# Exchanging the rotary halves by SBUF-to-SBUF transfers in a fused decoder layer

### What is the reference?

```python
def _rotate_half(t):
    t1, t2 = jnp.split(t, 2, axis=-1)
    return jnp.concatenate([-t2, t1], axis=-1)
...
q_r = q * cos + _rotate_half(q) * sin
k_r = k * cos + _rotate_half(k) * sin
...
scores = jnp.einsum('bhnd,bhkd->bhnk', q, k) * scale
scores = jnp.where(valid[None, None], scores, -jnp.inf)
att = jax.nn.softmax(scores, axis=-1)
...
x = _layernorm(x + _L0_attn_ref(x, ...), axis=-1)
x = _layernorm(x + _L0_xattn_ref(x, ctx_1024, ...), axis=-1)
x = _layernorm(x + _L0_ffn_ref(x, ...), axis=-1)
```

### What does the change do?

VectorE makes one sine product of all 128 partitions, in place, and then the cosine product. SyncE waits for the sine product and issues two SBUF-to-SBUF transfers of 64 partitions x 2 KB (128 KB each), which put each half on the other half's partitions in a new tile `swapped`. GpSimd waits for the cosine product and for both transfers and adds `swapped` instead of the second half of `rope`. SyncE's weight loads are put in the same order of steps, behind the transfers of q and k of that step.

```diff
@@ -77,6 +77,7 @@
         o_hi = sb("o_hi", [P, HEADS * DM], F32R)
         o_lo = sb("o_lo", [P, HEADS * DM], F32R)
         rope = sb("rope", [P, 4, PAIR])
+        swapped = sb("swapped", [P, 2, PAIR])
         qr = sb("qr", [P, 2, PAIR])
         kr = sb("kr", [P, 2, PAIR])
         masked = sb("masked", [P, 2, SW])
...
@@ -310,25 +313,42 @@
             sp.dma_start(lora_b[:, :], lora_bT).then_inc(ffn_in, 16)
             sp.dma_start(tri[:, :], below).then_inc(ffn_in, 16)
             load(QK_H0, 1, 1)
-            load(QK_H1, 1, 1)
-            load(WV, 1, 1)
+
+            def swap_halves(it, slot, crossed, half_swapped, n):
+                h = HD // 2
+                wait(sp, crossed, it, slot, 1, 1)
+                sp.dma_start(swapped[0:h, n // 2, :], rope[h:HD, n + 1, :]).then_inc(half_swapped, 16)
+                sp.dma_start(swapped[h:HD, n // 2, :], rope[0:h, n + 1, :]).then_inc(half_swapped, 16)
+
+            def step(it, slot):
+                swap_halves(it, slot, q_crossed, q_swapped, 0)
+                swap_halves(it, slot, k_crossed, k_swapped, 2)
+                n = it * 2 + (slot + 3) // 2
+                if not isinstance(it, int):
+                    load((slot + 1) % 2, n, n - GROUPS * loop_half[0])
+                elif n < 2 * GROUPS:
+                    load((slot + 1) % 2, n, n % GROUPS)
+                v = it * 2 + (slot // 2 + 1)
+                if not isinstance(it, int) and loop_half[0] == 0 or isinstance(it, int) and v < GROUPS:
+                    load((WV, WO)[slot % 2], v, v)
+
+            step(0, 0)
             sp.wait_ge(mix_ready, BATCH)
             sp.dma_start(x_second, x_T[:, :, PAIR:2 * PAIR]).then_inc(xT2_in, 16)
-            load(QK_H0, 2, 2)
-            load(WO, 1, 1)
-            with sp.Fori(2, GROUPS - 1) as n:
-                load(QK_H1, n, n)
-                load(WV, n, n)
-                load(QK_H0, n + 1, n + 1)
-                load(WO, n, n)
-            load(QK_H1, GROUPS - 1, GROUPS - 1)
-            load(WV, GROUPS - 1, GROUPS - 1)
-            load(QK_H0, GROUPS, 0)
-            load(WO, GROUPS - 1, GROUPS - 1)
-            with sp.Fori(0, GROUPS - 1) as g:
-                load(QK_H1, g + GROUPS, g)
-                load(QK_H0, g + (GROUPS + 1), g + 1)
-            load(QK_H1, 2 * GROUPS - 1, GROUPS - 1)
+            for slot in range(1, SLOTS):
+                step(0, slot)
+            loop_half[0] = 0
+            with sp.Fori(1, PASS - 1) as it:
+                for slot in range(SLOTS):
+                    step(it, slot)
+            for slot in range(SLOTS):
+                step(PASS - 1, slot)
+            loop_half[0] = 1
+            with sp.Fori(PASS, 2 * PASS - 1) as it:
+                for slot in range(SLOTS):
+                    step(it, slot)
+            for slot in range(SLOTS):
+                step(LAST_IT, slot)
             for part, done, count in ((B0, x3_done, 2), (B1, x3_done_act, 2), (T4, x3_done_act, 3),
                                       (T5, x3_done_act, 4), (T6, x3_done, 3), (T7, x3_done, 4)):
                 sp.wait_ge(done, count)
@@ -656,19 +676,17 @@
         @block.vector
         def _(dve):
             def q_scale(it, slot):
-                rotate(it, slot, q_ready, q_rotated, bank_q, 0).then_inc(q_scaled, 1)
+                rotate(it, slot, q_ready, q_rotated, bank_q, 0, q_crossed, q_scaled)
 
             def k_scale(it, slot):
-                rotate(it, slot, k_ready, k_rotated, bank_k, 2).then_inc(k_scaled, 1)
-
-            def rotate(it, slot, ready, rotated, src, n):
+                rotate(it, slot, k_ready, k_rotated, bank_k, 2, k_crossed, k_scaled)
+
+            def rotate(it, slot, ready, rotated, src, n, crossed, scaled):
 
                 wait(dve, ready, it, slot, 1, 1)
                 wait(dve, rotated, it, slot, 1, 0)
-                h = HD // 2
-                dve.tensor_tensor(rope[:, n, :], src[:, :], cosT[:, :], ALU.mult)
-                dve.tensor_tensor(rope[0:h, n + 1, :], src[h:HD, :], sinT[h:HD, :], ALU.mult)
-                return dve.tensor_tensor(rope[h:HD, n + 1, :], src[0:h, :], sinT[0:h, :], ALU.mult)
+                dve.tensor_tensor(rope[:, n + 1, :], src[:, :], sinT[:, :], ALU.mult).then_inc(crossed, 1)
+                dve.tensor_tensor(rope[:, n, :], src[:, :], cosT[:, :], ALU.mult).then_inc(scaled, 1)
 
             def mask_and_max(it, slot):
                 for b in range(2):
@@ -1086,10 +1104,11 @@
                                    weight_part(piece, it, slot, 0).bitcast(F32),
                                    ALU.subtract).then_inc(lo_done[piece], 1)
 
-            def rotate(it, slot, scaled, n, dst, rotated):
+            def rotate(it, slot, scaled, half_swapped, n, dst, rotated):
                 wait(pool, scaled, it, slot, 1, 1)
+                wait(pool, half_swapped, it, slot, 32, 32)
                 wait(pool, scores_ready, it, slot, 2, -2)
-                pool.tensor_tensor(dst[:, slot % 2, :], rope[:, n, :], rope[:, n + 1, :],
+                pool.tensor_tensor(dst[:, slot % 2, :], rope[:, n, :], swapped[:, n // 2, :],
                                    ALU.add).then_inc(rotated, 1)
 
             def step(it, slot):
@@ -1098,8 +1117,8 @@
                     weight_low(ahead[1] % 2, *ahead)
                 if half_of(it) == 0:
                     weight_low((WV, WO)[slot % 2], it, slot)
-                rotate(it, slot, q_scaled, 0, qr, q_rotated)
-                rotate(it, slot, k_scaled, 2, kr, k_rotated)
+                rotate(it, slot, q_scaled, q_swapped, 0, qr, q_rotated)
+                rotate(it, slot, k_scaled, k_swapped, 2, kr, k_rotated)
                 if first(it) and slot == 2:
                     pool.wait_ge(xhi_done, 2)
                     pool.tensor_tensor(x_lo[:, :, PAIR:2 * PAIR], x_second,
```

More of the change, by code:

```diff
@@ L192, in build @@
             sem(n) for n in ("q_scaled", "k_scaled", "q_rotated", "k_rotated"))
+        q_crossed, k_crossed, q_swapped, k_swapped = (
+            sem(n) for n in ("q_crossed", "k_crossed", "q_swapped", "k_swapped"))
         scores_ready, masked_done, exp_done, rinv_done, probs_done = (
```

### What did one profiled run look like?

One profiled execution on the slowest core, in us unless ns is written; L12 is line 12 of the kernel. 1 busy time (PEld: TensorE's weight loads), 2 busy tenths in 40 slices (PEclk: granted clock), 3 DMA queues, 4 the chain that ended last, 5 costly groups with the idle time before them and its releaser, 6 DMA issues.

```text
span 349.6 us, 7039 instructions
## 1 busy us (share of the span) xinstructions
PE 334.1 (96%) x2048; PEld 288.1 (82%) x2048; DVE 295.5 (85%) x923; ACT 166.3 (48%) x496; POOL 164.2 (47%) x157
## 2 busy tenths in 40 slices
PE   5799799999999999999999999999999999999984
PEld 2578688888888989888888888888888788988763
DVE  0699999899888888888888888888889998987784
ACT  2385555555555555544444444444444245551351
POOL 0656666555555555544444444434445434313443
PEclk9999899999999999999999999999999999999999
DMA  7914102222212111000000001000000000000002
GB/s 223 391 36 148 63 30 85 62 68 60 59 48 63 52 51 55 30 19 20 27 31 30 32 31 33 30 30 30 30 30 32 0 3 0 1 32 2 1 2 88
DMA packets 9926, 17.98 MB, mean 51 GB/s; under 512 B 1200, under 2 KB 2224, under 8 KB 9776
## 3 DMA queue, kind: packets, MB, share of 16 engines
q1 hardware_dynamic: 9904, 17.71, 15.4%
HBM read 16.66 MB, written 1.05 MB: 51 GB/s over the span
## 4 chain that ended last, share of the span: by engine, by line
PE 72%; DVE 15%; issue 5%; POOL 2%; ACT 2%; DMA 2%; SPq 1%; POOLq 0%; DVEq 0%; ACTq 0%
PE bank_vy L344 22%; PE bank_q L344 10%; PE bank_k L344 10%; PE bank_s L389 5%; PE bank_o L410 5%; PE bank_t L399 4%; PE bank_s L388 3%; PE bank_o L412 3%; PE bank_t L398 3%; DVE rope L670 2%; PE bank_t L397 2%; DVE rope L671 2%; DVE rope L669 2%; DMA stage<-w_qk_dram 2%; DVE stats L769 1%
## 5 line engine op out<-in xcount | busy, mean ns | idle before, releaser
L1085 POOL TENSOR_TENSOR qk_lo<-stage,qk_hi 128x512 fp32r<-128x512 f32 x32 | 42.0, 1313 | 75.6 <-ACT qk_hi L911 75.6
L1092 POOL TENSOR_TENSOR qr<-rope 128x512 f32<-128x512 f32 x32 | 40.8, 1275 | 49.4 <-DVE rope L671 49.4
L938 ACT ACTIVATE vals<-bank_vy 128x512 f32<-128x512 f32 x32 | 19.1, 596 | 88.0 <-PE bank_vy L344 88.0
L1092 POOL TENSOR_TENSOR kr<-rope 128x512 f32<-128x512 f32 x32 | 40.8, 1275 | 25.4 <-DVE rope L671 25.4
L929 ACT ACTIVATE probs<-masked,nmin 128x128 f32<-128x128 f32 x64 | 25.2, 394 | 37.1 <-DVE nmin L679 37.1
L679 DVE CUSTOM_DVE_ANT_0 masked<-bank_s,mask 128x128 f32<-128x128 f32 (+1 forms) x128 | 35.0, 320 | 5.8 <-issue 5.5
L344 PE MATMUL bank_vy<-v_hi,x_hi 128*128 (+1 forms) x128 | 36.9, 288 | 0.1
L344 PE MATMUL bank_vy<-o_hi,head_hi 128*128 (+1 forms) x122 | 36.9, 303 | 0.0
L344 PE MATMUL bank_vy<-v_hi,x_lo 128*128 (+1 forms) x128 | 36.3, 283 | 0.0
L344 PE MATMUL bank_vy<-v_lo,x_hi 128*128 (+1 forms) x128 | 36.0, 281 | 0.0
L344 PE MATMUL bank_vy<-o_hi,head_lo 128*128 (+1 forms) x122 | 34.5, 283 | 0.0
(11 more groups left out here) (175 smaller groups left out, 956.2 us busy)
## 6 DMA issues: line engine op xcount, KB each, us to landing
stage<-w_qk_dram SPq DMA_DIRECT2D x32, 256.0 KB, 2.6
stage<-w_v_dram SPq DMA_DIRECT2D x8, 256.0 KB, 3.1
stage<-w_o_dram SPq DMA_DIRECT2D x8, 256.0 KB, 2.7
acc<-x_nat_dram SPq DMA_DIRECT2D x1, 1024.0 KB, 7.8
kr<-ctx_T_dram SPq DMA_DIRECT2D x2, 256.0 KB, 3.1
rope<-x_T_dram SPq DMA_DIRECT2D x1, 512.0 KB, 6.0
energy<-x_T_dram SPq DMA_DIRECT2D x1, 512.0 KB, 4.8
out_dram<-acc SPq DMA_DIRECT2D x2, 256.0 KB, 2.5
```

The lines of the kernel that those rows point to most:

```text
L938: act.activation(vals[:, pair, b, :, :].rearrange("p m n -> p (m n)"), bank_vy[:, :], ACT.Copy).then_inc(v_copied, 1)
L1085: pool.tensor_tensor(weight_part(piece, it, slot, 1), staged(piece), weight_part(piece, it, slot, 0).bitcast(F32), ALU.subtract).then_inc( ...
L1092: pool.tensor_tensor(dst[:, slot % 2, :], rope[:, n, :], rope[:, n + 1, :], ALU.add).then_inc(rotated, 1)
```

### What were the times without the change?

| what | value |
|---|---|
| time, median of 3 runs | 352.11 us (351.83 to 352.74) |
| span of the profiled execution | 349.6 us |
| TensorE matmul busy | 334.1 us (96%) |
| VectorE busy | 295.5 us (85%) |
| GpSimd busy | 164.2 us (47%) |
| ScalarE busy | 166.3 us (48%) |
| DMA moved | 17.98 MB, mean 51 GB/s |
| chain that ended last | PE 72%, DVE 15%, issue 5% |

### Faster or slower?

Change in run time: +1.0%.

| | kernel before | changed kernel |
|---|---|---|
| time, us | 352.35 (351.83 to 352.74) | 356.14 (354.44 to 361.11) |
| ratio, 95% interval | | 1.010 (1.0073 to 1.0127) |
| VectorE busy, us | 295.5 | 253.1 |
| TensorE busy, us | 334.1 | 334.5 |
| span of the execution shown, us | 349.6 | 353.5 |

The change makes the kernel 1.0% slower, although it takes 42.4 us of work off VectorE. A second measurement gave 1.0104 (1.0021 to 1.0187). The executions of the changed kernel differ among themselves more than those of the kernel before: eight timed ones lay between 353.0 and 367.7 us, where those of the kernel before stayed between 351.3 and 353.6 us. The ratios leave out those more than 1.5% above the fastest of their kernel, and the profile shown here is of an execution of usual length, 355.29 us.

A forecast was written before the change was run, and what follows sets the result against it. TensorE was taken as the bound where the change acts; 1.2 + 0.8 = 2.0 us gained in the first steps, 0.2 us lost at the end, 1.8 us net, 352.1 to 350.3 us, range 347.8 to 353.4.

The forecast's parts named there:

- TensorE paces the steady steps, so VectorE's saving is worth nothing there.: Steady steps: TensorE's matmuls bound them, so some 44 us less VectorE busy time over 32 units changes nothing in the time.
- The transfer costs 2.6 us, half of it covered, so the sums come 1 us late.: Between sine product and GpSimd's sum: 2.6 us transfer, about half covered by the cosine product; k's sum about 1 us later.
- Only the last unit is tight; elsewhere nearly a whole step lies between the sum and the scores.: Last unit: k's sum ended 1.17 us before the scores, so the added wait just fits or costs some tenths.
- The first steps gain 1.2 us, and 0.8 us come back from the 1.27 us wait for the probabilities.: First steps: shorter rotation before the cross attention's maxima gains 1.2 us; TensorE's later wait for normalised probabilities returns 0.8 us.
- The end loses 0.2 us.: Last unit: the added wait for k's sum before the scores was counted as 0.2 us lost.
- The strongest way to the other side: GpSimd's later work falls on VectorE's normalisation, 353.8 us.: Each step: queued transfers and stretched normalisation make TensorE wait 0.1 us, giving 353.8 us; slower had chance 0.18.

### Why was the prediction wrong?

The forecast was 350.3 us (347.8 to 353.4) and faster; the kernel took 356.14 us, 1.0% slower than the 352.35 us before. The main cause: the exchange by transfer makes GpSimd's sums for q and k late, and in the first of the 32 units (one head of one pair of sequences each) they then run beside VectorE's SBUF-to-SBUF multiplies, and each multiply takes as long as a whole GpSimd instruction. A pair of multiplies took 2.49 us in place of 0.62 us, the step to unit 2 grew from 8.47 to 12.15 us, and TensorE ran at the low clock behind its wait. One step later TensorE waited for the late sum itself, which cost another 1.7 us. Two runs show it from both sides: with transfers of the same size kept but not waited for, the kernel took 348.41 us against 351.79 us; with no transfer at all, and GpSimd merely kept busy for 5 us at that place, the kernel before took 356.89 us.

- *TensorE paces the steady steps, so VectorE's saving is worth nothing there.* Right: VectorE's busy time fell by 42.4 us (some 44 us were forecast) and the steps stayed at 9.01 us. The row was misread by a slice: TensorE's tenths stand at nine from the sixth slice on, the fifth is a seven.
- *The transfer costs 2.6 us, half of it covered, so the sums come 1 us late.* Right in size where the queue was empty: k's sum came 0.76 us later in a steady step, and 0.98 us later in the last unit. The 2.6 us, the landing of a 256 KB load, stood for only a part of the way: k's sum began 2.97 us after the end of its sine product (124.56 to 127.53), of which 1.1 us went by until the second of the two transfers was issued. Far too small in the first units. In unit 0 the queue was still full with the first loads and q's sum began 5.35 us after its sine product; in unit 1 the transfers sat behind a 512 KB load and it was 8.4 us.
- *Only the last unit is tight; elsewhere nearly a whole step lies between the sum and the scores.* This is the step that failed. It asked only who reads the sum, and put at nothing what the sum does to VectorE. The time of the sum also decides which VectorE instructions it runs beside: the steady steps had 0.73 to 0.98 us between the end of k's sum and the next multiplies, and have 0.23 us or less now; the first steps, where the wait was longest, had none left. And in unit 1 even the reader had to wait, 1.44 us.
- *The first steps gain 1.2 us, and 0.8 us come back from the 1.27 us wait for the probabilities.* The first had no wait to remove: in the kernel before TensorE was busy for all but 0.3 us from the 14th to the 38th us. The steps to units 2 and 3 lose 5.4 us, and even where nobody waited for the transfers they lost 0.7 us. The second was priced too low: the step to unit 4 wins 3.9 us here, and 3.7 us without the wait for the transfers, since two waits (1.27 and 0.65 us) go and with them the low clock behind them (granted 0.50 for 3 us). Without the wait for the transfers the kernel gains 3.4 us in all (351.79 to 348.41), where 2.0 us were forecast.
- *The end loses 0.2 us.* The last unit's scores began no later against the steady steps than before, though k's sum now ended 0.19 us ahead of them instead of 1.17 us. From the start of unit 29 to the end it is 79.4 us against 78.8 us; these 0.6 us are lost in the last 19 us, and their cause stays open. The kernel before with GpSimd kept busy at the start, which has no transfer, spent 0.4 us more there too.
- *The strongest way to the other side: GpSimd's later work falls on VectorE's normalisation, 353.8 us.* That was the mechanism that came about. Its price was spread thinly over all steps, 0.1 us in each; in the executions of usual length that were traced, the steady steps pay nothing and a few of the first pay up to 3.7 us, while in one long execution nearly every step from unit 7 to unit 29 paid, up to 1.4 us. The row that showed it was in hand, a multiply of 2.01 us with GpSimd beside it against 0.29 us without, and it was used for a gain only.

The Trainium skill (SBUF — State Buffer, section Who interferes with whom) says that VectorE in a two-port mode, which such a multiply by a per-partition factor may enter, and GpSimd take turns on one shared pair of ports, each for a whole instruction. The traces agree: a multiply of 0.29 us begun at 57.03 us, behind a GpSimd sum that ran from 56.89 to 58.18, ended at 58.28, and GpSimd's own instructions kept their 1.3 us.

Two repairs of the start were tried. With unit 0 crossed by VectorE as before, the kernel took 354.46 us, and the loss moved to unit 1, whose transfers waited behind the 512 KB load; with these issued ahead of the load as well, it took 353.65 us, 0.37% (0.10 to 0.64) above the kernel before; its trace had lost the two stalls and had three smaller ones instead, of 0.67, 1.01 and 1.64 us, where the sums of the next units met the probabilities' multiplies. What stays open is the rest: with transfers from unit 4 on only, the kernel was still 0.48% (0.13 to 0.84) slower, though its trace lost its time mostly where it has no transfer, and three of six executions took 360 to 363 us. One long execution of the changed kernel showed the meeting repeated in nearly every step from unit 7 to unit 29; whether the long ones of that variant do the same was not seen.

### What carries over to other kernels?

An engine that is off the critical path and has time to spare can still not be moved freely: before its work is made later, look at which instructions of the other engines it will run beside at the new time, and read the gap to them, not only the gap to the reader of the result. Price a transfer between two engines from the end of the producer to the start of the consumer, with the issue of each piece and what stands in the queue at that moment, and price it in the first steps separately. Where a multiply from SBUF to SBUF has two lengths in one trace, look for what runs beside the longer one: the two must not meet. And count a gain only where the trace shows a wait of the bounding engine that it would remove, with the low clock behind it.

### What did the runs show of the hardware?

- VectorE's multiply of 128x128 from SBUF to SBUF took 0.29 us alone, 1.25 us where it began just behind a GpSimd sum of 1.29 us, and 2.01 us (35.99 to 38.00, kernel before) beside GpSimd's subtraction that ran until 37.92. GpSimd lost nothing. With GpSimd busy without a gap, VectorE got through about one multiply for each GpSimd instruction. A product that reads PSUM kept its time: the sine product took 0.69 us beside GpSimd (36.81 us, changed kernel) as without.
- Five microseconds of extra GpSimd work at the wrong place cost 5.1 us of kernel time: the low clock (granted 0.50 for 4 us) came on top of TensorE's waits.
- A sine product of 128 partitions from PSUM took 0.69 us, as long as one of 64 partitions, and two full-height products back to back started 0.60 us apart (25.13 and 25.73 us), where the half-height ones of the kernel before started 0.70 us apart.
- 17 MB more of SBUF-to-SBUF traffic (DMA share 0.44 in place of 0.17 in the 100th to 130th us) left the compute instructions at their lengths (GpSimd's sum for k 1.28 us, VectorE's masking 0.32 us, ScalarE's exponential 0.39 us in both); only the weight loads landed later, those for q and k 2.9 us after their issue in place of 2.6 us.
